# Weight loads leave the gating stage, its small work changes engines, and the picks move by transposes

## The chip, the cores and the metric

The kernel runs on one core of a Trainium2 chip. The metric is device time in microseconds; a comparison uses the median of several executions.

## The reference, cut to what matters

The input is an image of 384 x 384 tokens with 128 channels. One layer does two things to it: a triangular mixing block with a gated output, and a feed-forward block in which every one of 64 experts picks its 8 best tokens.

```python
xn = layer_norm(_ln_c(x), norm_a, norm_b)
left = (xn @ Wl + bl) * sigmoid(xn @ Wlg + blg)
right = (xn @ Wr + br) * sigmoid(xn @ Wrg + brg)
out = einsum('bkjd,bkid->bijd', left, right) / n
x = x + (layer_norm(out, on_a, on_b) * sigmoid(xn @ Wog + bog)) @ Wo + bo
t = tokens(x); y = _ln_t(t)
probs = softmax(y @ gate_w.T + gate_b, over the tokens)
topv, topi = the 8 best tokens of each expert
pooled = sum over an expert's 8 picks of topv * y[topi]
h = gelu([pooled, 1] @ weight1[e]);  o = [h, 1] @ weight2[e]
t = t, with topv * o added to the rows topi
```

`weight1` is 64 x 129 x 512 and `weight2` 64 x 513 x 128, some 16.8 MB each.

## The kernel before, in words

Every engine has its own program, and semaphores order them; nothing is planned at run time. The work falls into four parts.

**Stage 1** (144 steps of 1024 tokens) normalises the tokens and makes left, right and gate, which go to DRAM. **Stage 2** (128 channels) multiplies right and left of one channel (`stage2` of TensorE, L1342), sums the products and their squares over the channels on VectorE (L1039, L1041) and stores them.

**The passage** follows. For each of three row tiles of 384 columns VectorE makes the mean, a Newton step on the reciprocal root that ScalarE began (`newton_step`, L1077 to L1080), and splits mean and deviation each into three bf16 parts (`split3`, L1065 to L1069). SP stores the parts (L551) and reads them back as statistics rows, `statrow` (`load_parts`, L518): the first one after the first tile, the next two after all three. TensorE transposes the roots (L1358), ScalarE copies them out (L850).

**Stage 3** has 144 steps of 1024 tokens, each with two halves of 512 (`h`) and a double buffer `b`. In a step:

- SP loads the mixed product and the gate (`load_mixed`, L510, L511), the statistics rows, and the original tokens (`load_x3`, L521), and stores the result (`store_result`, L528).
- TensorE expands the statistics (L1366), projects (L1375, L1376), transposes (L1385) and makes the logits (L1393).
- VectorE applies the weights (`weighted`, L1103), takes the statistics of the step before (`statistics3`, L1123, and `moments3`, L1132), adds the residual to half 0 (`residual`, L1114), and takes the 8 maxima of the logits and their places (L1141, L1147).
- GpSimd copies a column of roots (`columns`, L681), multiplies by the gate (`gate`, L686), negates the maxima (`negate_max`, L698), keeps the maxima every second step (`keep`, L702, L703), makes the power -1/2 of the variances (`scales`, L709), and adds the residual to half 1 (`residual_rest`, L692).
- ScalarE scales half 1 (L886), exponentiates the logits (L876), normalises (L904) and copies the transposed tokens (L895).

ScalarE's loop is also cut into 29 pieces, and between them its queue issues 28 of the 32 loads of `weight1` (`load_w1`, L868, 512 KB each). The last four, whose place in the arena is in use until then, are issued after the loop.

**The picking** is a chain on VectorE: the gate bias is added to all 1152 candidates (L1173), then the 8 best of each half and their places (L1174 to L1183). The halves are brought together by a DMA of `pack` (L576), ranked, and the picks are spread over partitions by four DMAs into `rowpick` (L580). A DMA to DRAM and one back give `allpick`. The rows are gathered (L743), normalised and pooled; then `weight1` (L1429), Gelu, `weight2` (L1442), and the rows are scattered back (L752). The first 2 MB of `weight2` are loaded early into `work`; the other 14 loads of 1 MB (L566) take the places of `weight1`, in pairs, as its products are done. The products with `weight1` begin with the last pair of groups. Each pair of `weight2` loads has one semaphore, on which TensorE waits for both.

Of the kernel before, what the change touches and what calls it, by code (L numbers as in the profile page):

```python
# [32 lines left out]
P = 128  # L33
CHUNK = 512
TILES = CHUNK // P
CENTRED = 5
TOP = 8
PARTS = 3
# [75 lines left out]
def build(nc, x, norm_a, norm_b, Wl, bl, Wr, br, Wlg, blg, Wrg, brg, Wog, bog, on_a, on_b, Wo, bo,  # L114
# [26 lines left out]
    with ExitStack() as ctx:  # L141
# [76 lines left out]

        CANDS = STEPS * TOP
# [51 lines left out]
        pack_hi = sb("pack_hi", [EXPERTS, 2 * TOP + 1])  # L271
# [47 lines left out]
        wtk = expo[:, :]  # L319


        banks = ctx.enter_context(nc.psum_tensor("banks", [P, 8, CHUNK], FP32))
        ps = [banks[:, n] for n in range(8)]

# [46 lines left out]
        s_rmap = sem("s_rmap")  # L371
        s_split = sem("s_split")
# [14 lines left out]
        s_ra = sem("s_ra")  # L387
        s_v3 = sem("s_v3")
# [11 lines left out]
        s_w1 = sem("s_w1")  # L400
        s_w2 = [sem(f"s_w2{n}") for n in range(WLOADS)]
        s_b1 = sem("s_b1")
        s_pack = sem("s_pack")
        s_hi = sem("s_hi")
        s_nm = sem("s_nm")
# [46 lines left out]
        def _(sp):  # L452
# [70 lines left out]
            def store_result(i, b):  # L523
                s = 2 * i + b
                sp.wait_ge(s_r3, mark(1, s, 1))
                sp.wait_ge(s_ra, mark(1, s, 1))
                settle(sp, s_tick_sp)
# [33 lines left out]
            w2_view = weight2[:, 0:HIDDEN, :].rearrange("(g j) (p c) n -> j p g (c n)", g=BANDS, c=HC)  # L561

            def load_w2(n):
                for j in range(2):
                    dst = w2_in_work[:, j] if n < 1 else w2_in_w1[:, 2 * n - 2 + j]
                    sp.dma_start(dst.rearrange("p g c n -> p g (c n)"), w2_view[2 * n + j]).then_inc(s_w2[n], 16)  # L566

            for b in range(2):
                sp.wait_ge(s_ost[b], 16 * (STEPS // 2))
# [4 lines left out]
            load_w2(0)  # L574
            sp.wait_ge(s_pack, 1)
            sp.dma_start(pack_hi[:, :], pack[EXPERTS:2 * EXPERTS, :]).then_inc(s_hi, 16)  # L576
            sp.wait_ge(s_pick, 1)
            for hh in range(2):
                for kind in range(2):
                    sp.dma_start(rowpick[EXPERTS * hh:EXPERTS * (hh + 1), kind, :],  # L580
                                 pick[:, kind, hh:TOP:2],
                                 allow_slow_non_contiguous=True).then_inc(s_rows, 16)
            sp.dma_start(picks_d.rearrange("k e -> e k"), pick[:, 0, :],
                         allow_slow_non_contiguous=True).then_inc(s_pst, 16)
            sp.wait_ge(s_pst, 16)
            sp.dma_start(allpick[:, :], picks_d.rearrange("(o k) e -> o (k e)", o=1).broadcast_to([P, PICKS])).then_inc(s_all, 16)
            for g in range(BANDS):
                sp.dma_start(pick_row[BAND * g:BAND * g + SIDE, :, :], pick[SIDE * g:SIDE * (g + 1), :, :]).then_inc(s_prow, 16)
            for n in range(1, WLOADS):
                sp.wait_ge(s_h1, n + 1)  # L590
                load_w2(n)

        @block.gpsimd
        def _(pool):
# [93 lines left out]
            def residual_rest(i, b):  # L688
                pool.wait_ge(s_x3[b], 16 * (i + 1))
                pool.wait_ge(s_zr, mark(1, 2 * i + b, 1))  # L690
                half = late_arena[:, 1, b, 1]
                nc.gpsimd.tensor_tensor(half, half, wv[:, 2, b, 1], ALU.add).then_inc(s_ra, 1)  # L692

            def negate_max(i, b):
                pool.wait_ge(s_e3, mark(1, 2 * i + b - 2, 1))
                pool.wait_ge(s_m3, mark(2, 2 * i + b, 1))
                settle(pool, s_tick_pool)
                nc.gpsimd.tensor_scalar(negmax[:, b], mx[:, b, 0:1], -1.0, 0.0, ALU.mult, ALU.add).then_inc(s_k3, 1)  # L698
# [5 lines left out]

            def scales(i, b):
                s = 2 * i + b
                pool.wait_ge(s_v3, mark(1, s, 1))
                pool.wait_ge(s_y3, mark(2, s - 2, 2))
                nc.gpsimd.tensor_tensor(rs[:, b], vv[:, b], mhalf[:, 0:2 * TILES], ALU.pow).then_inc(s_n3, 1)  # L709

            def stage3(i):
                for b in range(2):
# [3 lines left out]
                    if in_range(i, b, -4, STEPS):  # L716
                        negate_max(*shifted(i, b, -4))
                        if b:
                            keep(i - 2)
                    if in_range(i, b, -1, STEPS):  # L720
                        scales(*shifted(i, b, -1))
                    if in_range(i, b, 0, STEPS):
                        residual_rest(i, b)

# [22 lines left out]
            pool.wait_ge(s_h1, 1)  # L747
# [9 lines left out]
        def _(act):  # L757
# [78 lines left out]
            for t in range(NT):  # L836
                nc.scalar.activation(newton[:, t], sum1[:, t], ACT.Square, scale=1.0 / DIM).then_inc(s_msq, 1)
            for t in range(NT):
# [14 lines left out]
            act.wait_ge(s_mix, mark(1, DIM - 1, 1))  # L853
            act.wait_ge(s_acc, mark(1, DIM - 1, 1))
            act.wait_ge(s_stst, 16 * NT)
            act.wait_ge(s_rtp, NT * NT)
            for b in range(2):
# [623 lines left out]
```

## Time and profile before

| | |
|---|---|
| median of 3 runs | 2883.23 us (2879.32 to 2885.48) |
| the profiled execution's own time | 2879.22 us |
| its span | 2877.5 us |
| busy: TensorE, VectorE, ScalarE, GpSimd | 2605.2, 2411.0, 2254.2, 1833.9 us |
| moved by DMA | 873.08 MB, 303 GB/s over the span |

The span goes from the first to the last instruction. A busy share is a mean over stages with different limits, so what a change in one stage is worth has to be read in that stage. GpSimd, for one, does nothing in stage 2.

### The profile page before, as it was taken

Reading aid. Unit: us, or ns where it says so; the run is one execution under the profiler, and the core shown is the slowest. Engines: PE = TensorE matmul, PEld = TensorE weight load, DVE = VectorE, ACT = ScalarE, POOL = GpSimd, SP = SyncE. Lnnn points to the kernel's source line nnn. Section 1 sums busy time; section 2 is a strip of 40 time slices with the busy share of each in tenths; the row PEclk is TensorE's granted clock in tenths of the full one; section 3 lists DMA queues with packets and bytes.
Section 4 is the critical chain, followed back from the end, with each engine's and each line's share of the span. In section 5 each row is a group of like instructions: output and inputs, shape, how many; then the busy total and the mean of one; then the engine's idle time right before and its main releaser. Section 6 shows DMA issues by size and latency. Waiting matters only on the chain.

```text
span 2877.5 us, 65085 instructions
## 1 busy us (share of the span) xinstructions
PE 2605.2 (91%) x14998; PEld 2144.7 (75%) x15070; DVE 2411.0 (84%) x4715; ACT 2254.2 (78%) x4283; POOL 1833.9 (64%) x1920
## 2 busy tenths in 40 slices
PE   7999999999999999999999999589899899988935
PEld 6888888888888887888888888566666666666623
DVE  6777777777777776999999999979899999988962
ACT  6888888888888887787778888568888888888840
POOL 7888888888888887000000000089999999999941
PEclk9999999999999999999999999789999999999978
DMA  5777777777776776999999999699999999999946
GB/s 197 273 270 266 268 273 270 268 265 272 272 269 263 272 272 248 327 332 329 320 324 332 332 331 337 229 336 374 364 365 373 366 373 365 372 355 359 365 147 214
DMA packets 281642, 873.08 MB, mean 303 GB/s; under 512 B 29710, under 2 KB 82080, under 8 KB 281600
## 3 DMA queue, kind: packets, MB, share of 16 engines
q1 hardware_dynamic: 270160, 854.87, 80.6%
q10 hardware_dynamic: 10800, 17.21, 2.0%
q0 software_dynamic: 640, 0.54, 0.2%
q8 instruction: 14, 0.23, 0.0%
q14 instruction: 28, 0.23, 0.0%
HBM read 492.97 MB, written 379.52 MB: 303 GB/s over the span
## 4 chain that ended last, share of the span: by engine, by line
PE 46%; DMA 18%; DVE 9%; issue 9%; POOL 8%; ACT 6%; SPq 3%; DVEq 1%; POOLq 0%; ACTq 0%
PE banks L1307 35%; DMA arena<-left_d 10%; DMA work<-gate_d 5%; PE banks L1296 4%; PE banks L1342 4%; POOL arena L686 3%; POOL arena L692 2%; ACT work L904 2%; PE banks L1393 2%; POOL rs L709 2%; ACT arena L828 2%; DMA work<-in_x_dram 1%; DVE bn L1123 1%; DVE arena L1114 1%; DVE arena L1041 1%
## 5 line engine op out<-in xcount | busy, mean ns | idle before, releaser
L1307 PE MATMUL banks<-x_parts,w_parts 128*128 128x512 f32 x4320 | 1067.4, 398 | 3.4 <-POOL x_parts L624 3.4
L1307 PEld LDWEIGHTS banks<-x_parts,w_parts 128*128 128x128 f32 x4320 | 791.2, 188 | 165.3 <-POOL x_parts L624 3.8
L1342 PE MATMUL banks<-left_parts,right_parts 128*128 128x384 f32 x3456 | 633.2, 342 | 58.4 <-ACT arena L829 51.0
L1342 PEld LDWEIGHTS banks<-left_parts,right_parts 128*128 128x128 f32 x3456 | 608.5, 191 | 82.8 <-issue 79.0
L982 DVE SCALAR_TENSOR_TENSOR arena<-banks,cols,arena 128x512 f32<-128x512 f32 x576 | 406.5, 747 | 247.4 <-ACT arena L794 244.3
L904 ACT ACTIVATE work<-arena,rs 128x128 f32<-128x128 f32 x1152 | 352.6, 388 | 126.6 <-POOL rs L709 126.6
L673 POOL DMA_DIRECT2D coef<-yt x3 | 1.5, 518 | 690.0 <-DVE yt L1033 690.0
L1375 PE MATMUL banks<-wo_sb,arena 128*128 128x128 f32 x2304 | 395.5, 300 | 6.3 <-DVE arena L1114 6.3
L686 POOL TENSOR_TENSOR arena<-arena,work 128x512 f32<-128x512 f32 x288 | 360.4, 1274 | 56.6 <-DVE arena L1103 56.2
L1375 PEld LDWEIGHTS banks<-wo_sb,arena 128*128 128x128 f32 x2304 | 359.9, 192 | 45.6 <-issue 16.7
L624 POOL TENSOR_TENSOR x_parts<-xn,x_parts 128x512 fp32r<-128x512 f32 x288 | 372.1, 1292 | 6.6 <-ACT x_parts L782 6.6
L618 POOL TENSOR_SCALAR arena<-arena,bn,rs 128x128 f32<-128x128 f32 x432 | 365.9, 856 | 0.5 <-POOL rs L611 0.5
L611 POOL TENSOR_TENSOR rs<-vv,mhalf 128x8 f32<-128x8 f32 x144 | 239.1, 1660 | 164.5 <-DVE vv L965 164.5
L800 ACT ACTIVATE arena<-banks,cols 128x512 f32<-128x512 f32 x288 | 198.5, 689 | 180.2 <-PE banks L1307 180.2
L1393 PE MATMUL banks<-yt,gate_t 128*64 128x512 f32 x576 | 214.0, 613 | 77.4 <-ACT yt L895 77.3
L972 DVE TENSOR_SCALAR arena<-arena,bn,rs 128x128 f32<-128x128 f32 x720 | 259.7, 438 | 5.7 <-POOL rs L611 5.4
L1376 PE MATMUL banks<-coef,statrow 128*128 128x128 bf16 x1152 | 253.4, 220 | 0.0
L709 POOL TENSOR_TENSOR rs<-vv,mhalf 128x8 f32<-128x8 f32 x144 | 237.6, 1650 | 6.5 <-DVE vv L1132 3.0
L811 ACT CAST right_parts<-arena 128x1152 fp32r<-128x1152 f32 x128 | 148.6, 1161 | 116.0 <-DMA arena<-right_d 88.4
L1103 DVE SCALAR_TENSOR_TENSOR arena<-work,cols,banks 128x512 f32<-128x512 f32 x288 | 201.0, 739 | 34.7 <-DMA work<-gate_d 19.8
L782 ACT ACTIVATE xn<-banks,cols 128x512 f32<-128x512 f32 x288 | 224.2, 779 | 2.0 <-PE banks L1296 2.0
L782 ACT ACTIVATE x_parts<-banks,cols 128x512 fp32r<-128x512 f32 x288 | 222.6, 773 | 0.0
(180 smaller groups left out, 4180.8 us busy)
## 6 DMA issues: line engine op xcount, KB each, us to landing
arena<-in_x_dram SPq DMA_DIRECT2D x144, 512.0 KB, 3.4
left_d<-arena SPq DMA_DIRECT2D x144, 512.0 KB, 2.6
right_d<-arena SPq DMA_DIRECT2D x144, 512.0 KB, 3.4
gate_d<-arena SPq DMA_DIRECT2D x144, 512.0 KB, 4.2
arena<-right_d SPq DMA_DIRECT2D x128, 576.0 KB, 5.7
arena<-left_d SPq DMA_DIRECT2D x128, 576.0 KB, 6.7
mixed_d<-arena SPq DMA_DIRECT2D x128, 576.0 KB, 4.3
work<-mixed_d SPq DMA_DIRECT2D x144, 512.0 KB, 4.8
```

The costliest lines, as they stand in the source:

```text
L618: last = nc.gpsimd.tensor_scalar(xhat[:, b, t], xin[:, b, t], mean_of(b, t), rs[:, b, t:t + 1], ALU.subtract, ALU.mult)
L624: nc.gpsimd.tensor_tensor(x_parts[:, LO, b, c], xn[:, b, c], x_parts[:, HI, b, c], ALU.subtract).then_inc(s_lo, 1)
L686: nc.gpsimd.tensor_tensor(gated[:, b, h], gated[:, b, h], gt[:, b, h], ALU.mult).then_inc(s_g3, 1)
L709: nc.gpsimd.tensor_tensor(rs[:, b], vv[:, b], mhalf[:, 0:2 * TILES], ALU.pow).then_inc(s_n3, 1)
L782: last = nc.scalar.activation(dst, ps[c][:, :], ACT.Identity, bias=cols[:, B_COL:B_COL + 1], scale=cols[:, A_COL:A_COL + 1])
L904: last = nc.scalar.activation(ys[:, b, h, c], summed[:, b, h, c], ACT.Copy, scale=rs[:, b, k:k + 1])
L972: last = nc.vector.tensor_scalar(xhat[:, b, t], xin[:, b, t], mean_of(b, t), rs[:, b, t:t + 1], ALU.subtract, ALU.mult)
L982: nc.vector.scalar_tensor_tensor(out=dst[:, b, CHUNK * c:CHUNK * (c + 1)], in0=ps[bank][:, :], scalar=cols[:, col:col + 1], in1=sig[:, c], ...
L1307: last = nc.tensor.matmul(ps[2 + k][:, :], w_parts[:, wq, k], x_parts[:, xq, b, c], start=((wq, xq) == TERMS[0]), stop=((wq, xq) == TERMS[ ...
L1342: last = nc.tensor.matmul(ps[NT * b + t][:, 0:GRID], lr_parts[RIGHT][:, rq, b, k, t * P:(t + 1) * P], lr_parts[LEFT][:, lq, b, k], start=( ...
L1375: nc.tensor.matmul(ps[2 + h][:, tok], gated[:, b, h, tok], wo_sb[:, :], start=True, stop=False)
L1393: nc.tensor.matmul(ps[6 + b][EXPERTS * h:EXPERTS * (h + 1), :], gate_t[:, :], yt[:, b, h], start=True, stop=True).then_inc(s_l3, 1)
```

## The change

- **Passage.** The third row tile is done by GpSimd from the split of the mean on; VectorE does the first two, each from beginning to end. ScalarE scales the means, which VectorE did. Each tile has its own semaphores, and SP loads the first three statistics rows after the first tile.
- **Stage 3.** `variances` on GpSimd takes the place of `moments3` on VectorE. `negate_max` goes to ScalarE, ahead of `scale_rest`. Of half 1's residual VectorE adds the first 128 of 512 columns (`add_rest`), GpSimd the other 384; the store and the statistics wait for both.
- **Weights.** ScalarE loads none. SP issues the first pair of 1 MB loads of `weight1` at step 142, six more pairs after its loop, and the last pair when the results are stored. Three loads of `weight2` are early, the third into `statrow`; the other 13 wait each for one group of products, not two. TensorE takes the groups in order and waits for `weight1` by pairs, for `weight2` one by one. The clearing of a part of `win2` waits for all products with `weight1`.
- **Picking.** The gate bias is added to the 8 best alone. `pack` and the picks are moved by two transposes each on TensorE, with copies by VectorE between them. The DMAs for `allpick` and `pick_row` go out on ScalarE's queue.

The diff, cut to its core:

```diff
+            w1_view = weight1[:, 0:DIM, :].rearrange("(g j) p n -> j p g n", g=BANDS)
+            def load_w1(n):
+                for j in range(2 * n, 2 * n + 2):
+                    sp.dma_start(w1_sb[:, j], w1_view[j]).then_inc(s_w1[n], 16)
...
+                    if isinstance(j, int) and 4 * j + r == STEPS - 2:
+                        load_w1(0)
...
-                sp.wait_ge(s_split, t + 1)
+                sp.wait_ge(s_split[t], 2)
                 sp.dma_start(stat_w[t], split[:, :, t]).then_inc(s_stst, 16)
                 if t == 0:
                     sp.wait_ge(s_stst, 16)
-                    load_parts(0, 0)
+                    for r in range(3):
+                        load_parts(0, r)
             sp.wait_ge(s_stst, 16 * NT)
-            for r in range(1, 3):
-                load_parts(0, r)
             quads(sp, STEPS, stage3, drain=1)
+            for n in range(1, WLOADS - 1):
+                load_w1(n)
...
+            load_w1(WLOADS - 1)
+            for j in range(SIDE):
+                if j >= W2_EARLY:
+                    sp.wait_ge(s_h1, j - W2_EARLY + 1)
+                load_w2(j)
```

GpSimd and VectorE in stage 3, and GpSimd in the passage:

```diff
-                half = late_arena[:, 1, b, 1]
-                nc.gpsimd.tensor_tensor(half, half, wv[:, 2, b, 1], ALU.add).then_inc(s_ra, 1)
-            def negate_max(i, b):
...
+                rest = late_arena[:, 1, b, 1, WHOLE * P:]
+                nc.gpsimd.tensor_tensor(rest, rest, wv[:, 2, b, 1, WHOLE * P:], ALU.add).then_inc(s_ra, 1)
+            def variances(i, b):
+                s = 2 * i + b
+                pool.wait_ge(s_bn, mark(1, STEPS + s, 1))
+                pool.wait_ge(s_n3, mark(1, s - 1, 1))
+                settle(pool, s_tick_pool)
+                nc.gpsimd.tensor_scalar(over_tiles(vv[:, b]), bn[:, b, :, :, SQUARES], 1.0 / DIM, EPS,
+                                        ALU.mult, ALU.add).then_inc(s_v3, 1)
...
+            for t in range(NT - 1, NT):
+                pool.wait_ge(s_mean, t + 1)
+                link(nc.gpsimd.tensor_copy(split[:, 0, t], sum1[:, t]))
+                link(nc.gpsimd.tensor_tensor(sum1[:, t], sum1[:, t], split[:, 0, t], ALU.subtract))
+                link(nc.gpsimd.tensor_copy(split[:, 1, t], sum1[:, t]))
...
+            link(nc.gpsimd.tensor_tensor(newton[:, last], rstd_map[:, last], rstd_map[:, last], ALU.mult))
+            link(nc.gpsimd.tensor_tensor(newton[:, last], newton[:, last], sum2[:, last], ALU.mult))
...
+            def add_rest(i, b):
+                dve.wait_ge(s_zr, mark(1, 2 * i + b, 1))
+                some = late_arena[:, 1, b, 1, 0:WHOLE * P]
+                nc.vector.tensor_tensor(some, some, wv[:, 2, b, 1, 0:WHOLE * P], ALU.add).then_inc(s_da, 1)
...
-                        moments3(*shifted(i, b, -1))
                     if in_range(i, b, 0, STEPS):
                         residual(i, b)
                     if in_range(i, b, -3, STEPS):
                         best_values(*shifted(i, b, -3))
                         best_places(*shifted(i, b, -3))
+                    if in_range(i, b, 0, STEPS):
+                        add_rest(i, b)
```

ScalarE in stage 3, and the picking:

```diff
+            def negate_max(i, b):
+                s = 2 * i + b
+                act.wait_ge(s_m3, mark(2, s, 1))
+                act.wait_ge(s_e3, mark(1, s - 1, 1))
+                nc.scalar.activation(negmax[:, b], mx[:, b, 0:1], ACT.Copy, scale=-1.0).then_inc(s_k3, 1)
...
-            cuts = [lambda n=n: load_w1(n) for n in range(4 * (WLOADS - 1))]
-            pairs(act, STEPS, stage3, drain=2, cuts=cuts)
+            pairs(act, STEPS, stage3, drain=2, lead=3)
...
-            link(nc.vector.tensor_scalar(cand[:, :, :], cand[:, :, :], gb_col[:, :], None, ALU.add))
+            link(nc.vector.tensor_scalar(pack[:, 0:TOP], pack[:, 0:TOP], gb_col[:, :], None, ALU.add))
...
+            pe.wait_ge(s_pack, 1)
+            nc.tensor.transpose(ps[0][0:2 * TOP + 1, 0:P], pack[:, :], ident[:, :]).then_inc(s_pt, 1)
+            pe.wait_ge(s_ptc, 1)
+            nc.tensor.transpose(pack_hi, pack_t[:, EXPERTS:2 * EXPERTS], ident[0:2 * TOP + 1, 0:2 * TOP + 1]).then_inc(s_hi, 1)
+            pe.wait_ge(s_pick, 1)
+            nc.tensor.transpose(ps[0][0:2 * TOP, P:P + EXPERTS], pick[:, :, :].rearrange("p q k -> p (q k)"),
+                                ident[0:EXPERTS, 0:EXPERTS]).then_inc(s_kt, 1)
+            pe.wait_ge(s_ktc, 1)
+            nc.tensor.transpose(ps[1][:, P:P + 2 * TOP], pick_t, ident[0:2 * TOP, 0:2 * TOP]).then_inc(s_rows, 1)
...
-            pool.wait_ge(s_h1, 1)
+            pool.wait_ge(s_h1, SIDE)
             nc.gpsimd.memset(win2_words[0], 0.0).then_inc(s_clear, 1)
```

## Rows read from the trace of the kernel before

**Rows 1.** Windows: busy us (instructions) by engine, TensorE's clock, DMA share, GB/s.

```profile
2100.00:2300.00 200.00, 181.85 (x1232) 132.35 (x1247) 182.35 (x460) 169.11 (x527) 189.69 (x233) 1.00 0.98 368
...
2760.00:2800.00 40.00, 5.89 (x25) 3.15 (x24) 27.38 (x60) 8.90 (x22) 6.23 (x11) 0.59 0.33 109
2800.00:2878.00 78.00, 38.28 (x660) 23.80 (x660) 21.22 (x52) 0.63 (x1) 16.10 (x11) 0.78 0.62 200
```

**Rows 2.** GpSimd's line L709: durations min/median/max in ns, first and last start.

```profile
L709 POOL TENSOR_TENSOR rs<-vv,mhalf x144: 1639/1648/1682, 1887.2 to 2758.2; 128x8 f32<-128x8 f32 x144
...
  ACT work L904: 126.6, 143
```

**Rows 3.** Timeline of GpSimd in two steps of stage 3: start, us, instruction.

```profile
2121.14 0.20 POOL L681 COPY rcol<-late 128x8 f32 x1
2121.29 2.51 POOL L686 TENSOR_TENSOR arena<-arena,work 128x512 f32<-128x512 f32 x2
2123.75 0.21 POOL L698 TENSOR_SCALAR negmax<-mx 128x1 f32<-128x1 f32 x1
2124.01 1.65 POOL L709 TENSOR_TENSOR rs<-vv,mhalf 128x8 f32<-128x8 f32 x1
2125.63 1.27 POOL L692 TENSOR_TENSOR arena<-arena,work 128x512 f32<-128x512 f32 x1
2126.84 0.19 POOL L681 COPY rcol<-late 128x8 f32 x1
...
2130.09 1.65 POOL L709 TENSOR_TENSOR rs<-vv,mhalf 128x8 f32<-128x8 f32 x1
```

**Rows 4.** Timeline of VectorE in the same stretch; idle time before it in brackets.

```profile
2120.43 1.39 DVE L1103 SCALAR_TENSOR_TENSOR arena<-work,cols,banks 128x512 f32<-128x512 f32 x2
...
2123.40 0.43 DVE L1132 TENSOR_SCALAR vv<-bn 128x8 f32<-128x8 f32 x1 [0.24 <-DVE bn L1123]
...
2126.39 1.39 DVE L1103 SCALAR_TENSOR_TENSOR arena<-work,cols,banks 128x512 f32<-128x512 f32 x2
```

**Rows 5.** DMA issues: count, KB each, median us from issue to landing.

```profile
work<-gate_d SPq DMA_DIRECT2D x144, 512.0 KB, 7.6
...
arena<-in_L_ffn_weight_dram ACTq DMA_DIRECT2D x32, 512.0 KB, 8.2
...
statrow<-stat_d SPq DMA_DIRECT2D x144, 36.0 KB
```

**Rows 6.** Timeline of the passage, all engines.

```profile
1850.80 0.56 DVE L1080 TENSOR_TENSOR arena<-arena 128x384 f32<-128x384 f32 x1
...
1851.99 0.55 ACT L850 COPY late<-banks 128x128 f32<-128x128 f32 x2 [2.08 <-PE banks L1358]
...
1869.51 0.36 DVE L1069 CAST arena<-arena 128x384 bf16<-128x384 f32 x1
...
1875.97 1.03 PE L1366 MATMUL banks<-statrow,coef 128*128 128x512 bf16 x2 [14.22 <-DMA statrow<-stat_d]
```

**Rows 7.** Timeline at the start of the picking, GpSimd and VectorE.

```profile
2770.01 1.42 DVE L1171 SCALAR_TENSOR_TENSOR late<-late,half_off 128x1152 f32<-128x1152 f32 x1 [0.95 <-ACT expo L876]
...
2770.78 1.44 POOL L736 TENSOR_SCALAR_AFFINE_SELECT work<-work 128x896 f32<-128x896 f32 x1
...
2771.47 1.37 DVE L1173 TENSOR_SCALAR late<-late,gb_col 128x1152 f32<-128x1152 f32 x1
```

**Rows 8.** Timeline of the picking and the experts, all engines.

```profile
2789.82 0.17 DVE L1191 COPY both<-pack_hi 64x16 f32<-64x16 f32 x1 [1.55 <-DMA pack_hi<-pack]
...
2799.15 0.17 DVE L1223 CAST token<-rowpick 128x4 int32<-128x4 f32 x1 [3.95 <-DMA rowpick<-pick]
...
2816.14 16.09 PE L1429 MATMUL banks<-arena,yt 128*32 128x512 f32 x128 [0.36 <-DVE yt L1247]
...
2822.00 29.95 SPq L566 DMA_DIRECT2D arena<-in_L_ffn_weight_dram  x14
...
2863.79 0.65 PE L1442 MATMUL banks<-arena 128*32 128x128 f32 x16 [1.90 <-DMA arena<-in_L_ffn_weight_dram]
```

More of the change, by code:

```diff
@@ L36 @@
 CENTRED = 5
+WHOLE = 1
 TOP = 8
@@ L370, in build @@
         s_sq = sem("s_sq")
-        s_rmap = sem("s_rmap")
-        s_split = sem("s_split")
+        s_rmap = [sem(f"s_rmap{t}") for t in range(NT)]
+        s_poolx = sem("s_poolx")
+        s_split = [sem(f"s_split{t}") for t in range(NT)]
         s_stst = sem("s_stst")
@@ L398, in build @@
         s_ost = [sem(f"s_ost{b}") for b in range(2)]
-        s_w1 = sem("s_w1")
-        s_w2 = [sem(f"s_w2{n}") for n in range(WLOADS)]
+        s_w1 = [sem(f"s_w1{n}") for n in range(WLOADS)]
+        s_w2 = [sem(f"s_w2{j}") for j in range(SIDE)]
         s_b1 = sem("s_b1")
@@ L715, in stage3 @@
                         gate(*shifted(i, b, 1))
[L716 to L719, printed above, removed]
+                    if in_range(i, b, -1, STEPS):
+                        variances(*shifted(i, b, -1))
+                    if b and in_range(i, b, -4, STEPS):
+                        keep(i - 2)
                     if in_range(i, b, -1, STEPS):
@@ L908, in stage3 @@
                 for b in range(2):
+                    if in_range(i, b, -4, STEPS):
+                        negate_max(*shifted(i, b, -4))
                     if in_range(i, b, 0, STEPS):
@@ L1068, in split3 @@
                 link(nc.vector.tensor_tensor(value[:, t], value[:, t], split[:, first + 1, t], ALU.subtract))
-                link(nc.vector.tensor_copy(split[:, first + 2, t], value[:, t]))
-            def mean(t):
-                link(nc.vector.tensor_scalar(sum1[:, t], sum1[:, t], 1.0 / DIM, None, ALU.mult))
+                nc.vector.tensor_copy(split[:, first + 2, t], value[:, t]).then_inc(s_split[t], 1)
+            for t in range(NT - 1):
+                dve.wait_ge(s_mean, t + 1)
                 split3(sum1, 0, t)
-            def newton_step(t):
                 dve.wait_ge(s_sq, t + 1)
@@ L1220, in _ @@
             nc.vector.tensor_scalar(pick[:, 1, :], pick[:, 1, :], ztot[:, 0:1], None, ALU.mult).then_inc(s_pick, 1)
-            dve.wait_ge(s_rows, 64)
+            dve.wait_ge(s_kt, 1)
+            for hh in range(2):
+                last = nc.vector.tensor_copy(pick_t[:, EXPERTS * hh:EXPERTS * (hh + 1)], ps[0][0:2 * TOP, P:P + EXPERTS])
+            last.then_inc(s_ktc, 1)
+            dve.wait_ge(s_rows, 1)
+            for hh in range(2):
+                side = slice(EXPERTS * hh, EXPERTS * (hh + 1))
+                link(nc.vector.tensor_copy(rowpick[side, :, :], both_halves[side, :, :, hh]))
             link(nc.vector.tensor_copy(token[:, :], rowpick[:, 0, :]))
@@ L1422, in _ @@
             pe.wait_ge(s_pl, 1)
[L1423 to L1430 removed]
+            for j in range(SIDE):
+                pe.wait_ge(s_w1[j // 2], 32)
+                for g in range(BANDS):
+                    last = nc.tensor.matmul(ps[2][BAND * g:BAND * (g + 1), :], win1[:, g, BAND * j:BAND * (j + 1)],
+                                            w1_sb[:, j, g], start=(j == 0), stop=(j == SIDE - 1))
                 last.then_inc(s_h1, 1)
@@ L1435, in _ @@
             pe.wait_ge(s_win, HC)
-            for n in range(WLOADS):
-                pe.wait_ge(s_w2[n], 32)
-                for j in (2 * n, 2 * n + 1):
-                    w2 = w2_in_work[:, j] if n == 0 else w2_in_w1[:, j - 2]
-                    for c in range(HC):
-                        for g in range(BANDS):
-                            last = nc.tensor.matmul(ps[1][BAND * g:BAND * (g + 1), 0:DIM], win2[c][:, g, BAND * j:BAND * (j + 1)],
-                                                    w2[:, g, c], start=(j == 0 and c == 0), stop=(j == SIDE - 1 and c == HC - 1))
+            for j in range(SIDE):
+                pe.wait_ge(s_w2[j], 16)
+                w2 = w2_place(j)
+                for c in range(HC):
+                    for g in range(BANDS):
+                        last = nc.tensor.matmul(ps[1][BAND * g:BAND * (g + 1), 0:DIM], win2[c][:, g, BAND * j:BAND * (j + 1)],
+                                                w2[:, g, c], start=(j == 0 and c == 0), stop=(j == SIDE - 1 and c == HC - 1))
             last.then_inc(s_h2, 1)
```

135 lines of the change are left out of this document (58 added, 77 removed).

## The prediction

> **What bounds the kernel now.** I read the windows by stage first. In the third stage DMA is busy 98% of the time, moving 368 GB/s, while GpSimd is busy 95% and VectorE and TensorE 91% each. After the stage DMA falls to 33% and then 62% [rows 1]. So the third stage has a nearly full transfer system and two nearly full engines, and the end has neither.
>
> Next, the cadence. The 144 reciprocal roots of L709, one a step, start from 1887.2 to 2758.2 [rows 2]: 871.0 us for 143 steps, 6.09 us each. The timeline of GpSimd shows what a step costs when nothing disturbs it: from one L681 to the next 5.70 us, with each instruction starting as the last one ends, and 6.08 from root to root in the step that also keeps the maxima [rows 3]. The two alternate, 5.89 on average, so 143 undisturbed steps take 842 us. The other 29 us are disturbances. VectorE has the same step: 5.96 us from one L1103 to the next, in which it waits for nothing but its own results, as the 0.24 us behind the statistics [rows 4].
>
> The list of DMA issues says what disturbs. A step moves four tensors of 512 KB and 36 KB of statistics rows [rows 5], 2.13 MB. At 368 GB/s and 98% busy, 375 GB/s is full rate, so a step's own transfers need 5.69 us. The weight loads on ScalarE's queue come on top: 28 of the 32 lie inside the loop, 14.7 MB, 39 us of transfers. The step's own 814 us and these 39 us make 853 of the 871: the stage is close to its transfer limit and, between disturbances, at its engine limit.
>
> **The third stage, part by part.** The first weight matrix leaves the stage except for its first 2 MB (at step 142). That gives back the 39 us of transfers; the engines' cadence of 842 us caps the gain by this edit alone at 29 us.
>
> GpSimd loses `negate_max` (0.26 us to the next start: 2123.75 to 2124.01) and gains `variances`, an eight-column operation of the same kind, priced at the same 0.26. Its `residual_rest` shrinks from 512 to 384 columns, a quarter of 1.27, 0.32 us [rows 3]. Its steps become 5.38 and 5.76, 5.57 on average.
>
> VectorE loses `moments3`: the idle 0.24 and the 0.43 of L1132, 0.67 us [rows 4]. It gains `add_rest`, 128 columns with two SBUF inputs. The nearest row is the 128x384 subtraction of 0.56 [rows 6]; a third of it, 0.19, is the floor, all of it the ceiling; I take 0.28. Its step becomes 5.96 - 0.67 + 0.28 = 5.57.
>
> ScalarE gains `negate_max` on one column. Of the 128x128 copy (0.55 for two) I take 0.28 as its ceiling [rows 6]. ScalarE now waits for L709 for 126.6 us in all, 0.9 a step [rows 2]; that covers it, and without the cover it would be 0.28 a step. The additional semaphore waits of `statistics3` stand for events one step old, priced at zero; queued behind them are `residual` and the maxima.
>
> What these sums leave out is that the two engines block each other. L1132 starts at 2123.40 and ends at 2123.83; GpSimd's gate product ends at 2123.80 [rows 3, 4]. The bias addition L1173 starts at 2771.47 and ends at 2772.84, 0.6 us after GpSimd's select L736 ended at 2772.23. And L736, 1.44 us long, began behind L1171, which has two SBUF inputs and ended at 2771.43 [rows 7]; 0.8 us from there to its end is what it needed itself. The new `add_rest` reads two SBUF operands as L1171 does, so I price it as blocking and blocked. The Trainium skill, "SBUF — State Buffer", section "Who interferes with whom", says of the port pair that both engines share that it is an exclusive lock held for a whole instruction, and that a VectorE instruction with two SBUF inputs contends with a GpSimd one that reads SBUF; at worst that is the third rival. The trace agrees for L1132 and L1173; for two inputs it has L1171 and L736 alone.
>
> Where does `add_rest` fall? It is attempted 5.96 - 0.67 = 5.29 us after VectorE's L1103 began. GpSimd's gate starts 0.86 after that L1103 (2121.29 against 2120.43), takes 2.46, `variances` 0.26, the root 1.62 (2124.01 to 2125.63) [rows 3, 4]: if GpSimd keeps up, `residual_rest` starts at 5.20, just ahead of `add_rest`; in the longer step, or whenever GpSimd is a little late, `add_rest` comes first, inside the root. If the root holds the lock too, GpSimd starts `residual_rest` up to 0.2 later: 5.57 to 5.77. GpSimd late is the state that lasts, since each `add_rest` ahead of it pushes it back and the keeping step adds 0.38.
>
> So the new step lies between 5.69 (transfers at full rate) and 5.89 (the old undisturbed cadence). Both double-buffer loops have little slack: L1103's input is requested after the gate two steps earlier and takes 7.6 us to land [rows 5]. I take 5.83: 143 x 5.83 = 834, a gain of 37 us.
>
> **The passage.** Now VectorE ends its last split at 1869.9, TensorE gets the second statistics rows at 1875.97, and projections follow [rows 6]. After: 30 of the 45 operations stay on VectorE, 15 go to GpSimd beside them. VectorE alone would need 30 x 0.49 (0.56 and 0.36 in about equal parts) = 15 us from 1846.5 and 2 us of waiting for the root's table: done by 1864, and the first projection some 8 us earlier, as three statistics rows are requested after the first tile alone. But all of these operations have two SBUF inputs or are casts, GpSimd's too. A GpSimd 128x384 operation by columns from 1.27 is 0.95 [rows 3]; a GpSimd cast is unknown between 0.2 (the short operations of rows 3) and 0.95, I take 0.6. Alternating, 8 x (0.95 + 0.56) + 7 x (0.6 + 0.36) = 19 us for two tiles, to 1865.5; then 7.4 us for tile 1, to 1873. TensorE's six late transposes wait for tile 1's root at 1870 and end at 1874, and the first projection starts at about 1876.5: no gain. Bounds: 8 us gained without blocking, 3 lost with casts of 0.95. I take 0.
>
> **The end.** The bias on the candidates (L1173, 1.37 us) becomes eight columns, 0.2: 1.2 us less [rows 7]. The hop of the packed maxima now leaves VectorE idle 1.55 behind a DMA, that of the picks 3.95 [rows 8]. A transpose hop is 0.63 (L1080 ends 1851.36, L850 starts 1851.99) [rows 6]; two and a copy make 1.6, no gain on the first, and with four small copies 2.0 on the second, 1.9 us gained. `rowpick` is ready 3.1 us earlier. Against it, 14 MB-sized loads of the first matrix and 3 of the second now run after the stage. One takes 2.98 us (14 from 2822.0 to 2863.8 [rows 8]), so 17 take 51 us from 2756 on, to about 2807 of the old clock. The first product started at 2816.1 [rows 8], so they are hidden, but the gather of picked rows (in the 17 us from 2799.15) meets the last of them. It loses nothing or all 3.1; I take 1.3, leaving 1.8 gained.
>
> From the first product on, the second matrix sets the end: its first load was issued at 2822.00, 5.9 us after the product began; it will be issued after a sixteenth of L1429's 16.09 us, 1.0, or 1.7 at the start, as the granted clock there is 0.78 on average [rows 1]: 4.2 gained. Thirteen loads instead of fourteen: 3.0. The last wait releases one load's products instead of two: 1.0. Together 10 us; bounds 4 and 12. The cleared win2 words come later by up to 15 us, hidden behind the 41 us of loads; the picks' DMAs wait on ScalarE's queue ahead of the Gelu, hidden likewise.
>
> **Sum.** 37 + 0 + 10 = 47 us. The profiled execution took 2879.2 us with its span of 2877.5; the median of the runs is 4.0 above it. 2879.2 - 47 = 2832, and with the 4.0, 2836.
>
> **The rivals.** (1) Transfers alone set the step, 5.72 us, with the engines never in each other's way: 143 x 5.72 = 818, 53 us gained, with 10 at the end and up to 8 in the passage, 2812 to 2820. For it: 39 us of traffic gone; against it: 5.57 on both engines leaves 0.15 for blocking. (2) `add_rest` misses its place in every other step: waiting for a 0.95 `residual_rest` it makes that step 6.35, the other 5.71, 6.03 on average: 862 us, 9 gained, and with the end 2864. (3) It misses in every step: 143 x 6.35 = 908, 37 lost, 2910, slower. The place is VectorE's attempt at 5.29 against GpSimd's start at 5.20; it decides as soon as GpSimd is never more than 0.1 us late. Against it: the keeping step is 0.38 longer and lets it in. It is what the Trainium skill's lock rule (above) makes of the step at worst. (4) The weights don't hide: the first product waits for them. They have 9 us to spare; at the 200 GB/s of the last stretch [rows 1] the 17 loads would last 89 us, 29 beyond the first product, and the total is 2865.
>
> **How the numbers follow.** Forecast, 2818 to 2857: 0.57. Rival 1: 0.16. Rival 2 or 4: 0.16, between 2857 and 2877. Rival 3: 0.07. No change, 0.04, where small losses meet. The range of 8 in 10 reaches into rivals 1 and 2: 2808 to 2868. A difference under 0.2%, 6 us, can't be told from none here. Faster is the forecast with rivals 1, 2 and 4, 0.89; same 0.04; slower 0.07.
>
> **What would show it.** L709 from step to step at 5.8 with DMA still above 95% in the third stage; VectorE without L1132; `add_rest` taking 0.3 us (right) or over 1 us and ending with GpSimd's `residual_rest` (rivals 2, 3); casts in the passage longer than 0.36 beside GpSimd; the first weight product not waiting for its load; thirteen second-matrix loads at 3 us each up to the end. I am wrong if the step stays above 6.0 or the weights arrive after the picks.

## The result, and the profile after

The median fell from 2881.8 us (13 runs, 2872.3 to 2890.0) to 2868.5 us (13 runs, 2857.6 to 2878.3). The ratio is 0.9955, with a 95% interval of 0.9941 to 0.9970: 13 us faster. I had forecast 47 us of gain, and 2868.5 lies just above the range (2808 to 2868).

Lines of the changed kernel that are named below, with those of before in brackets: root L725 (L709), `normalise` L939 (L904), copy of the transposed tokens L930 (L895), logits L1428 (L1393), maxima L1167 (L1141), indices L1173 (L1147), `add_rest` L1146, `weighted` L1127 (L1103), `gate` L699 (L686), `variances` L717, `residual_rest` L705 (L692), `scale_rest` L921 (L886).

The windows by stage come first: span and busy us (instructions) of PE (TensorE), PEld (its weight loads), DVE (VectorE), ACT (ScalarE) and POOL (GpSimd), then TensorE's clock, DMA share, GB/s.

```profile
2100.00:2300.00 200.00, 181.50 (x1245) 132.29 (x1243) 178.49 (x460) 170.69 (x561) 184.13 (x232) 1.00 0.97 350
2760.00:2800.00 40.00, 2.31 (x8) 0.69 (x6) 24.48 (x61) 2.93 (x10) 12.35 (x11) 0.56 1.06 337
2800.00:2867.00 67.00, 38.11 (x660) 24.03 (x660) 17.84 (x50) 1.91 (x2) 8.57 (x6) 0.78 0.71 246
```

Against [rows 1] GpSimd is busy 184 of 200 us where it was 190, VectorE 178 where it was 182, and the transfers moved from the third stage into the picking (337 GB/s there, 109 before). The two fullest engines became lighter; ScalarE, which took over `negate_max`, went from 169 to 171. Yet the roots of the third stage, by the trace of their line (durations in ns, first and last start), say:

```profile
L725 POOL TENSOR_TENSOR rs<-vv,mhalf x144: 1647/1648/1681, 1882.6 to 2752.1; 128x8 f32<-128x8 f32 x144
```

That is 869.4 us for 143 steps, 6.08 each, against 871.0 [rows 2]. Cut at the same places, the two profiled spans (2877.5 and 2867.3) divide so: up to the end of stage 2's last product 1838.4 and 1838.2 us; from there to the first root of stage 3, 48.9 and 44.5; first to last root 871.0 and 869.4; from the last root to the end 119.3 and 115.3. So the passage gained 4.4, the third stage 1.6 and the end 4.0.

The chain of waits in the third stage, 2100 to 2700 (who waited for whom: us in total, times, longest):

```profile
ACT work L939 <- POOL rs L725: 88.5, 98, 1.7
...
PE banks L1428 <- ACT yt L930: 52.9, 53, 1.3
DVE mx L1167 <- PE banks L1428: 45.8, 49, 1.0
POOL arena L699 <- DVE arena L1127: 34.9, 50, 1.0
...
POOL rs L725 <- POOL vv L717: 13.5, 49, 0.3
DVE arena L1127 <- DMA work<-gate_d: 1.0, 3, 0.5
```

The transfers are no longer waited for: 1.0 us in 600. What is left is a ring, a chain of waits that comes back to where it began: ScalarE waits for GpSimd's root, TensorE for ScalarE's copy, VectorE for TensorE's logits, GpSimd for VectorE's weights. The last three come about 50 times each, which is once in two steps; ScalarE waits in every step, 1.36 and 0.42 us in turn. The timeline of two steps, in order of time over the four engines (start, us, instruction, idle time ahead of it), follows that ring round once:

```profile
2132.84 1.65 POOL L725 TENSOR_TENSOR rs<-vv,mhalf 128x8 f32<-128x8 f32 x1 [0.28 <-POOL vv L717]
2134.61 2.45 ACT L939 ACTIVATE work<-arena,rs 128x128 f32<-128x128 f32 x8 [1.36 <-POOL rs L725]
2136.97 1.04 ACT L930 COPY yt<-banks 128x512 f32<-128x512 f32 x2
2137.68 1.46 PE L1428 MATMUL banks<-yt,gate_t 128*64 128x512 f32 x4 [1.03 <-ACT yt L930]
2139.38 0.70 DVE L1167 MAX8 mx<-banks 128x8 f32<-128x512 f32 x1 [0.96 <-PE banks L1428]
...
2140.31 0.69 DVE L1173 FIND_INDEX8 ix<-mx,banks 128x8 uint32<-128x512 f32 x1
2140.92 0.39 DVE L1146 TENSOR_TENSOR arena<-arena,work 128x128 f32<-128x128 f32 x1
2141.23 1.39 DVE L1127 SCALAR_TENSOR_TENSOR arena<-work,cols,banks 128x512 f32<-128x512 f32 x2
...
2142.05 2.51 POOL L699 TENSOR_TENSOR arena<-arena,work 128x512 f32<-128x512 f32 x2 [0.69 <-DVE arena L1127]
2144.51 0.20 POOL L717 TENSOR_SCALAR vv<-bn 128x8 f32<-128x8 f32 x1
2144.99 1.65 POOL L725 TENSOR_TENSOR rs<-vv,mhalf 128x8 f32<-128x8 f32 x1 [0.28 <-POOL vv L717]
```

From the root at 2132.84 to the root at 2144.99 are 12.15 us, and every link starts when the one before it lets it. The ring closes over two steps, because the logits of a step wait for a copy that stands behind `normalise` of the next step on ScalarE. Two steps took 12.15; half of it is 6.08, the step that was measured. In before the same ring had neither `add_rest` (0.31, 2140.92 to 2141.23) nor `variances` and the wait behind it (0.48, 2144.51 to 2144.99), but GpSimd's `negate_max` (0.26, [rows 3]): 12.15 - 0.31 - 0.48 + 0.26 = 11.62, an estimate. GpSimd's two steps took 5.70 + 6.08 = 11.78 [rows 3], and VectorE's 5.96 [rows 4] and 5.90, 11.86. The rows leave out two waits: GpSimd's 0.17 for VectorE, which lies within the 11.78, and VectorE's 0.35 for a gate row, which the 5.90 leaves out:

```profile
2127.20 2.50 POOL L686 TENSOR_TENSOR arena<-arena,work 128x512 f32<-128x512 f32 x2 [0.17 <-DVE arena L1103]
2132.64 1.40 DVE L1103 SCALAR_TENSOR_TENSOR arena<-work,cols,banks 128x512 f32<-128x512 f32 x2 [0.35 <-DMA work<-gate_d]
```

So by this estimate the ring stood 0.24 us under VectorE's two steps and did not show: in the whole of before, VectorE's maxima waited for the logits 4 times, 7.0 us in all. The change made GpSimd and VectorE lighter and put 0.53 on the ring.

The passage (timeline):

```profile
1846.67 0.91 POOL L752 TENSOR_TENSOR arena<-arena 128x384 f32<-128x384 f32 x1
1846.72 1.08 DVE L1103 CAST arena<-arena 128x384 bf16<-128x384 f32 x1
1847.64 0.51 POOL L753 CAST arena<-arena 128x384 bf16<-128x384 f32 x1
1847.83 0.74 DVE L1104 TENSOR_TENSOR arena<-arena 128x384 f32<-128x384 f32 x1
...
1867.22 0.36 DVE L1107 CAST arena<-arena 128x384 bf16<-128x384 f32 x1
```

VectorE's cast takes 1.08 instead of the 0.36 of [rows 6] and ends 0.22 after GpSimd's subtraction: blocked, as forecast. Its next subtraction, beside a cast of GpSimd, takes 0.74 instead of 0.56. All is done at 1867.6, 29.4 after stage 2's last product; before it was 1869.9, 31.5 after. The other 2.3 of the 4.4 gained come behind it: before, TensorE then waited for its second statistics rows until 1875.97 [rows 6], and now its projections start at 1867.63 and 1869.24 without such a wait.

The picking and the experts (timeline):

```profile
2788.78 0.17 DVE L1258 CAST token<-rowpick 128x4 int32<-128x4 f32 x1
...
2805.26 0.87 DVE L1269 BATCH_NORM_STATS2 bn<-work 128x6 f32<-128x128 f32 x4 [15.36 <-DMA work<-out_dram,rowidx]
...
2811.61 16.16 PE L1470 MATMUL banks<-arena,yt 128*32 128x512 f32 x128 [0.36 <-DVE yt L1282]
...
2813.60 28.17 SPq L591 DMA_DIRECT2D arena<-in_L_ffn_weight_dram  x13
...
2854.49 0.65 PE L1482 MATMUL banks<-arena 128*32 128x128 f32 x16
```

Counted from the last exponential (2769.9 before, 2763.8 now), the rows' indices are ready after 25.9 us instead of 30.2, but VectorE then sits 15.36 us for the gathered rows, 9.46 before. The first product starts 1.6 us later than before by this count. From it to the end are 55.7 us instead of 61.4.

### The profile page after: what moved, and what is told of

Read it like the earlier page. It is cut to its first block and busy times, and to the rows that moved or that the text cites. A ratio compares the mean times of both kernels' runs of the same rounds, so it can differ in the third digit from the quotient of the medians.

```text
span 2867.3 us, 65804 instructions
## 1 busy us (share of the span) xinstructions
PE 2604.6 (91%) x15074; PEld 2142.3 (75%) x15074; DVE 2393.0 (83%) x4702; ACT 2264.0 (79%) x4430; POOL 1818.6 (63%) x1935
## 5 line engine op out<-in xcount | busy, mean ns | idle before, releaser
L939 ACT ACTIVATE work<-arena,rs 128x128 f32<-128x128 f32 x1152 | 352.6, 389 | 134.3 <-POOL rs L725 134.3
L686 POOL DMA_DIRECT2D coef<-yt x3 | 1.5, 515 | 688.5 <-DVE yt L1071 688.5
L699 POOL TENSOR_TENSOR arena<-arena,work 128x512 f32<-128x512 f32 x288 | 360.2, 1271 | 54.2 <-DVE arena L1127 54.1
L1428 PE MATMUL banks<-yt,gate_t 128*64 128x512 f32 x576 | 214.5, 615 | 83.9 <-ACT yt L930 80.7
L725 POOL TENSOR_TENSOR rs<-vv,mhalf 128x8 f32<-128x8 f32 x144 | 237.3, 1648 | 20.1 <-POOL vv L717 19.5
L1000 DVE BATCH_NORM_STATS2 bn<-arena 128x6 f32<-128x256 f32 x576 | 207.4, 421 | 6.3 <-DMA arena<-in_x_dram 6.3
```

Of the source, the lines that this page charges most:

```text
L699: nc.gpsimd.tensor_tensor(gated[:, b, h], gated[:, b, h], gt[:, b, h], ALU.mult).then_inc(s_g3, 1)
L939: last = nc.scalar.activation(ys[:, b, h, c], summed[:, b, h, c], ACT.Copy, scale=rs[:, b, k:k + 1])
```

## The experiments

Three theories were put down. **A**: the ring over two steps sets the cadence. **B**: VectorE and GpSimd block each other at `add_rest`, every other step (rival 2 of the prediction). **C**: transfers set the step. Every experiment also ran the kernel before; ratios are to that. "Step" is (last root - first root) / 143 of the profiled execution, "pair" the median time of two steps over the whole stage, "tail" from the last root to the end. Steps and tails are better compared than spans: stage 2, in which these kernels are the same, ended between 1831.8 and 1843.3 us in their profiled executions.

| kernel | median us | ratio (95%) | step | pair | tail |
|---|---|---|---|---|---|
| before | 2881.8 | 1 | 6.09 | 12.06 | 119.3 |
| changed | 2868.5 | 0.9955 (0.9941 to 0.9970) | 6.08 | 12.16 | 115.3 |
| old engines | 2851.9 | 0.9897 (0.9881 to 0.9914) | 5.98 | 11.98 | 116.4 |
| no add_rest | 2848.3 | 0.9892 (0.9875 to 0.9908) | 5.96 | 11.94 | 116.3 |
| copy first | 2862.0 | 0.9935 (0.9918 to 0.9951) | 6.05 | 12.12 | 114.3 |
| add_rest early | 2872.5 | 0.9950 (0.9932 to 0.9968) | 6.08 | 12.17 | 117.3 |
| both orders | 2834.7 | 0.9832 (0.9809 to 0.9854) | 5.87 | 11.65 | 112.1 |
| copy first, no add_rest | 2853.2 | 0.9907 (0.9878 to 0.9937) | 5.95 | 11.87 | 113.0 |
| engines alone, on before | 2887.9 | 1.0017 (1.0002 to 1.0032) | 6.12 | 12.16 | 120.5 |
| copy first, on before | 2880.1 | 0.9997 (0.9983 to 1.0011) | 6.11 | 12.07 | 118.7 |
| gather first | 2865.3 | 0.9946 (0.9929 to 0.9962) | 6.11 | 12.16 | 111.0 |
| both orders, gather first | 2829.1 | 0.9810 (0.9789 to 0.9832) | 5.84 | 11.66 | 110.0 |
| the same, two tiles each | 2829.9 | 0.9826 (0.9797 to 0.9856) | 5.82 | 11.57 | 109.9 |

**Old engines.** The changed kernel with the third stage's work divided as before: `moments3` is on VectorE again, `negate_max` on GpSimd, and `residual_rest` adds all 512 columns. Two small synchronisations of the change stay (`settle`, in `scales` on GpSimd and in `statistics3` on VectorE); what they cost was not measured.

> The changed kernel with the third stage's engine edits undone (maxima negated on GpSimd, variances on VectorE, the residual of half 1 whole on GpSimd); the moved weights, the passage and the picking stay. Theory A, a chain over two steps through four engines (root, normalise, copy of the transposed tokens, logits, maxima, add_rest, weights, gate, variances, next root but one: 12.15 us from the changed kernel's timeline): without add_rest and with the variances off the chain it is 11.58, under GpSimd's own 11.78, so the step is 5.89 and the total about 2841. Theory B, VectorE and GpSimd blocking each other at add_rest: also 5.89, 2841. Theory C, transfers set the step: 6.08 as in the changed kernel, 2868.

Measured 2851.9: the division of the work between engines, which made GpSimd and VectorE lighter, cost 17 us (13.7 in the stage). C falls. Moving the weights is thus worth 15.3 us in the stage (871.0 to 855.7), half of its cap of 29. A and B gave 5.89 a step, and it took 5.98. In 600 us (2100 to 2700) VectorE is busy for 555.3 and waits 36.0 behind its own results, while GpSimd waits for VectorE:

```profile
DVE vv L1159 <- DVE bn L1150: 20.7, 100, 0.2
DVE ix L1174 <- DVE mx L1168: 15.3, 100, 0.2
POOL arena L698 <- DVE arena L1124: 12.7, 51, 0.7
```

So, as far as the waits show, VectorE sets this step, and not GpSimd's 5.89.

**No add_rest.** GpSimd adds all of half 1 again; everything else is as changed.

```diff
-                rest = late_arena[:, 1, b, 1, WHOLE * P:]
+                rest = late_arena[:, 1, b, 1]
...
-                    if in_range(i, b, 0, STEPS):
-                        add_rest(i, b)
```

> The changed kernel without add_rest: GpSimd adds all 512 columns of half 1. Theory A: the chain loses 0.31, 11.84 for two steps, and GpSimd's own work grows to 5.92 a step, so 5.92, total about 2846. Theory B: the same step without blocking, 5.92, 2846. Theory C: no change, 2868.

Measured 2848.3. GpSimd got work back and the kernel became 20 us faster: the step falls to GpSimd's own cadence, in which it waits for nothing but its own `variances`. A and B both said this.

**Copy first.** ScalarE copies the transposed tokens ahead of the next `normalise`. This cuts the ring: the logits no longer wait for a root.

```diff
-                    if in_range(i, b, -1, STEPS):
-                        normalise(*shifted(i, b, -1))
                     if in_range(i, b, -2, STEPS):
                         copy_transposed(*shifted(i, b, -2))
+                    if in_range(i, b, -1, STEPS):
+                        normalise(*shifted(i, b, -1))
```

> The changed kernel, all edits kept, with one change of order on ScalarE: copy_transposed of step s-2 ahead of normalise of step s-1, so that the copy no longer waits behind the root. Theory A: the chain through the root is cut, and the step falls to what the fullest engine or the transfers need, 5.6 to 5.8, total 2818 to 2832. Theory B: add_rest still meets GpSimd's operations, 6.08, 2868. Theory C: 6.08, 2868.

Measured 2862.0, none of the three. The wait of the maxima for the logits is gone from the chain of waits, and still two steps take 12.12. The timeline of GpSimd and VectorE shows what took its place:

```profile
2129.34 1.65 POOL L725 TENSOR_TENSOR rs<-vv,mhalf 128x8 f32<-128x8 f32 x1 [0.28 <-POOL vv L717]
...
2130.77 0.27 DVE L1146 TENSOR_TENSOR arena<-arena,work 128x128 f32<-128x128 f32 x1
...
2136.62 1.00 POOL L705 TENSOR_TENSOR arena<-arena,work 128x384 f32<-128x384 f32 x1
...
2136.84 0.92 DVE L1146 TENSOR_TENSOR arena<-arena,work 128x128 f32<-128x128 f32 x1
```

In one step `add_rest` falls inside the root and takes 0.27; in the next it is attempted 0.22 after `residual_rest` began, takes 0.92 and ends 0.14 after it. This is B, and it appears as soon as A is gone. VectorE's maxima now wait for GpSimd's `keep` as well (19.1 us in 600, 49 times), so the two engines hold each other. The Trainium skill, "SBUF — State Buffer", section "Who interferes with whom", says that a VectorE instruction with two SBUF inputs contends with a GpSimd one that reads SBUF, and that issue order decides who waits; the second pair agrees with it (0.92 against 0.27). The first has 0.27 beside a root, where nothing was held up.

**add_rest early.** VectorE adds its strip right behind `residual`, where GpSimd has its variances and root.

```diff
+                    if in_range(i, b, 0, STEPS):
+                        add_rest(i, b)
                     if in_range(i, b, -3, STEPS):
                         best_values(*shifted(i, b, -3))
                         best_places(*shifted(i, b, -3))
-                    if in_range(i, b, 0, STEPS):
-                        add_rest(i, b)
```

> The changed kernel with one edit: VectorE adds its strip (add_rest) right behind its residual, ahead of the maxima and the indices, and no longer between the indices and the weights. Theory A (the chain over two steps, 12.15 us, sets the pair): the chain loses the 0.31 us of add_rest between the indices and the weights, so 11.85 a pair, 5.92 a step, stage of some 848, kernel about 2848. Theory B (VectorE's add is held up by GpSimd's add every other step, 12.12 a pair): the new place lies beside GpSimd's variances and root and not beside its half of the residual; B alone also expects about 2848 or less, down to 2825 if nothing else binds. Theory C (transfers): 2868.

Measured 2872.5, with a pair of 12.17: no gain, and both theories missed. The timeline shows why:

```profile
2141.99 1.46 PE L1428 MATMUL banks<-yt,gate_t 128*64 128x512 f32 x4 [1.10 <-ACT yt L930]
2142.33 1.11 ACT L921 ACTIVATE arena<-banks,rcol 128x128 f32<-128x128 f32 x4
2143.47 0.29 DVE L1146 TENSOR_TENSOR arena<-arena,work 128x128 f32<-128x128 f32 x1 [0.69 <-ACT arena L921]
2143.86 0.70 DVE L1167 MAX8 mx<-banks 128x8 f32<-128x512 f32 x1
```

`add_rest` needs half 1 scaled, and `scale_rest` stands behind the same `normalise` and copy on ScalarE. It ends at 2143.44, as the logits do (2143.45), so the 0.39 of `add_rest` with its gaps lies ahead of the maxima instead of behind the indices. The ring keeps its length.

**Both orders.** The two edits together.

> The changed kernel with both orders changed: ScalarE copies the transposed tile ahead of the next normalise, and VectorE adds its strip right behind its residual. If A and B are two limits of nearly the same size, each hidden behind the other, this takes both away, and the step falls to that of the fullest engine or the transfers, 5.6 to 5.8 us: stage 800 to 830, kernel 2805 to 2832, well below either edit alone. If only A is at work, about what the earlier add gives alone (2848) or 2835; theory C: 2868.

Measured 2834.7, a pair of 11.65. That is just above the range for two limits, and at the 2835 put down for A alone; the time by itself does not tell these apart, but "copy first", where A was cut and 12.12 stayed, does. One edit alone gave 6.5 us (copy first) or, within its interval, nothing (add_rest early); both give 34. Against "add_rest early" only the ring is cut, for 38 us; against "copy first" only `add_rest` moves, for 27. No engine's work was changed. The window, and `add_rest` beside a root in it:

```profile
2100.00:2300.00 200.00, 178.54 (x1273) 128.27 (x1288) 185.02 (x477) 179.68 (x575) 190.13 (x239) 1.00 0.98 361
```

```profile
2132.03 1.79 POOL L725 TENSOR_TENSOR rs<-vv,mhalf 128x8 f32<-128x8 f32 x1 [0.28 <-POOL vv L717]
...
2132.04 0.28 DVE L1146 TENSOR_TENSOR arena<-arena,work 128x128 f32<-128x128 f32 x1
```

Now `add_rest` takes 0.28 and the root 0.14 longer, and VectorE waits for gate rows again (18.7 us in 600).

**Copy first, no add_rest.** The first edit of "copy first" and that of "no add_rest" together.

> The changed kernel with ScalarE's copy ahead of its normalise, and without add_rest: GpSimd adds all of half 1. The chain over two steps is cut and there is no strip to be held up, so GpSimd alone is left: its work was 194.5 of 200 us at 5.96 a step, that is 5.8 a step and 5.85 with its own waits, stage 835 to 850, 2832 to 2845. Against both orders changed this prices add_rest where it is in nobody's way: no more than 10 us. If the chain was not the limit: 2848 as without the swap.

Measured 2853.2 (runs from 2843.6 to 2858.2), a pair of 11.87: above the range, and closer to what was expected if the chain is not the limit there. Without `add_rest` the ring is an estimated 12.15 - 0.31 = 11.84 and GpSimd's pair 11.87 to 11.94, so cutting the ring gives nothing there. `add_rest` in the right place and with the ring cut is worth 18 us, more than the 10 I expected.

**Engines alone, on before.** The weights stay on ScalarE's queue inside the loop, passage and picking are as before; only the division of stage 3's work is that of the change.

> The kernel before (ScalarE still issues the weights' loads in the third stage, old passage, old picking) with only the third stage's division between engines of the changed one: negated maximum on ScalarE, variances on GpSimd, add_rest on VectorE. Theory A: the chain over two steps is 12.15 us at least, and the loads' waits come on top: 6.1 to 6.3 a step, 2881 to 2905, not faster than before. By the sums of the engines' work (the prediction's way): GpSimd 0.3 us a step lighter, 2840 to 2870.

Measured 2887.9, a pair of 12.16 and the ring's waits in the chain of waits: theory A's range. By themselves these edits cost 6 us, though by the engines' sums they should have gained.

**Copy first, on before.**

> The kernel before with the copy ahead of the normalise, nothing else. Its chain over two steps is 11.58 us, shorter than GpSimd's own 11.77, and a disturbed pair of 12.2 comes from the weights' loads. Theory A expects no change within 0.3% (2873 to 2890): the order becomes worth something only once the engines' work and the loads are lightened. If the order by itself is what costs, 10 us or more are gained (below 2872).

Measured 2880.1, no change, as A expected. The order costs nothing while something else is slower.

**Gather first.** SP waits for the gathered rows before it issues the three early loads of the second weights.

```diff
+            sp.wait_ge(s_gat, 16 * GROUPS)
             for j in range(SIDE):
```

> The changed kernel, in which the three early loads of the second matrix are issued only when the gathered rows have landed. If the gather's 15.4 us (9.5 before) come from sharing the DMA engines with these loads, it is back near 10 and the total falls by 4 to 6, about 2863. If it is slow for another reason (the last loads of the first matrix, or itself), less than 2 us change.

Measured 2865.3, the tail 4.3 us shorter. VectorE's wait for the gathered rows fell back from 15.36 to what it was in before (9.46; this kernel's lines are one further down):

```profile
DVE bn L1270 <- DMA work<-out_dram,rowidx: 9.3, 1, 9.3
```

**Both orders, gather first.**

> Both orders changed as in the run before, and the three early loads of the second weights wait until the gathered rows have landed. The gather then loses less to them: 4 us less than both orders alone, about 2801 to 2828; nothing if the second weights' loads, which follow one another to the end, set the time.

Measured 2829.1, just above the expected range. The tail is 2.1 shorter than with both orders alone and the wait 11.8 instead of 15.7; the two ratios' intervals overlap.

**The same, with two tiles each.** VectorE adds 256 columns of half 1 and GpSimd 256 (`WHOLE = 2`).

> The kernel with both orders changed and the gather first, and VectorE adds 256 of the 512 columns of half 1 instead of 128. GpSimd (192 of 200 us busy in it) becomes about 0.3 us a step lighter, VectorE (188) about 0.15 heavier. If GpSimd is what sets the 5.84 us a step, the step falls towards VectorE's, 5.7 to 5.8 (2807 to 2825). If the transfers set it (0.99 busy, a pair of 11.66), nothing changes: 2826 to 2832. If VectorE is then held up by GpSimd again, it is slower: 2840 or more.

Measured 2829.9: nothing changes, although GpSimd became lighter:

```profile
2100.00:2300.00 200.00, 183.78 (x1295) 130.12 (x1311) 190.18 (x480) 181.64 (x583) 185.91 (x242) 1.00 0.99 366
```

```profile
POOL arena L700 <- DVE arena L1128: 28.8, 57, 1.1
...
DVE arena L1128 <- DMA work<-gate_d: 10.1, 25, 0.6
```

GpSimd is no longer the limit of that kernel. The DMA share of 0.99 and the waits for gate rows speak for the transfers as the next one, near 5.7 to 5.8 a step. VectorE is the rival: from 2100 to 2700 it is busy for 569.1 and waits 15.4 behind its own results. No experiment separates the two. The best versions measured are thus both orders with the gather first, with one tile or two on VectorE: 2829.1 and 2829.9 us, some 1.8% under the kernel before.

## Why the prediction was wrong

**The failed step** is "So the new step lies between 5.69 (transfers at full rate) and 5.89 (the old undisturbed cadence)". The upper bound assumed that a step cannot be slower than the old cadence when the two fullest engines have less to do. The engines' sums themselves held: GpSimd was forecast at 5.57 a step and was busy 184.13 / 200 x 6.08 = 5.60; VectorE was forecast at 5.57 and needed 178.49 / 200 x 6.08 = 5.43 and the 0.15 of its own wait. Neither set the step. The ring through four engines did, 12.15 for two. The change took `negate_max` out of this ring and put `variances` and `add_rest` into it, and I priced each of them on its engine alone. I had looked for loops only in the transfers ("Both double-buffer loops have little slack").

The 5.89 was itself too low. It is GpSimd's cadence; I had read VectorE's 5.96 beside it and called it the same step. With the weights moved and the old division of work the step was 5.98, and by the waits VectorE set it.

In numbers: taking the weights out was capped at 29 us, and 15.3 came ("old engines"); by VectorE's 11.86 for two steps the cap was 871.0 - 143 x 5.93 = 23. The new division of the work was to bring the other 8 of the 37 and took 13.7 instead (855.7 to 869.4), so the stage gained 1.6. With the ring and the blocking both removed, the kernel takes 2834.7, where I had predicted 2836. That is partly luck: the stage then gained 32.4 where I had 37, the passage 4.4 where I had 0, and the end 7.2 where I had 10.

**Rival 2** gave 2864 and a pair of 12.06, near the measured 12.16, but by the wrong mechanism, so its nearness is luck. In the changed kernel `add_rest` is held up by only 0.1 (0.39 at 2140.92, 0.29 free). The blocking it describes is real, and appeared at once when the ring was cut. Rival 1's condition, engines never in each other's way, is nearly met with both orders (5.87) and two tiles each (5.82). Rival 3 and rival 4 did not occur: the first product waited for VectorE's copy, not for weights.

**The signs to look for.** DMA stayed above 95%, which I had named as a sign of the forecast; it was 0.97 with almost nobody waiting for it (1.0 us in 600), so it could not tell. `add_rest` took 0.27 and 0.39 in turn, near the 0.3 I had named for being right, as it was the ring and not the blocking that failed the forecast. The step above 6.0 was the sign of a wrong forecast, and it came.

The Trainium skill, "Perfetto Trace Analysis", section "Identifying the Most-Contended Engine", advises to take the engine with the highest occupancy as the one to optimise first. Here GpSimd was that engine (184 of 200 us); giving it 10 us more of work per 200 made the kernel 20 us faster ("no add_rest"). In this trace the rule does not hold, because the ring was longer than any engine's sum.

**The passage**, forecast at 0, gained 4.4 (bounds 8 and -3). The blocking was there, but I had the two engines alternate strictly. From L753 at 1847.64 to GpSimd's next cast at 1849.40 two operations of each engine fit into 1.76 us, where my sum had 0.95 + 0.56 + 0.6 + 0.36 = 2.47. GpSimd's cast (0.51 here) was near the 0.6 that I had taken; strict alternation was the wrong term. The first projection, which I had at 1876.5, started at 1867.63.

**The end**, forecast at 10, gained 4.0. The indices came 4.2 us earlier (forecast 3.1). The gather lost 5.9 where I took 1.3 and had capped it at the 3.1 gained. I had let it meet the last of the 17 loads, and it did; the cap was wrong. "Gather first" shows that the three early loads of the second matrix, the last of the 17, cost it all of this. From the first product on I forecast 8.2 and got 5.7: the first load 3.9 earlier (forecast 4.2) and 1.0 from the finer last wait held, but "thirteen loads instead of fourteen" gave 0.9, not 3.0. From the first issue to the last load's products, thirteen took 40.9 us (2813.60 to 2854.49) and fourteen 41.8 [rows 8]. The windows show where the thirteen lose. In their first two stretches of 5 us they move 220 and 363 GB/s (before 237 and 382), and in the last three stretches of 1 us, from 2851, 127, 82 and 25 GB/s (before, from 2861, 317, 76 and 18); in between both kernels move some 385. Why stays open.

## What to carry to other kernels

Sum each engine's step, but follow the waits round once as well: write down the ring of waits through all engines, over as many steps as it takes to close, and count every edit on that ring too. A ring just below the slowest engine (an estimated 0.24 us of 11.86 here) does not show, and becomes the limit as soon as that engine is lightened. When undoing one suspected limit gives almost nothing, undo two together before dropping either.

## What was not expected of the hardware

- GpSimd's root did not hold up `add_rest`: 0.28 inside it, with the root 0.14 longer (1.79 against 1.65). A GpSimd addition did: 0.92.
- A DMA busy share of 0.97 at 350 GB/s went with almost no waiting (1.0 us in 600); with two tiles each the same stage ran at 0.99 and 366 GB/s, and gate rows were waited for 10.1 us.
- Four small gathers landed after a median of 11.5 us behind three 1 MB loads, and after 6.2 when those loads waited for them. With both orders changed it was 12.3 and 8.7.
